# Gaps and strides in small VectorE operands, and one product moved to GpSimd

## The diff under test

The source of the one-hot comparison gets a gap after every 11 numbers; the scaled logits and their exponentials are stored with tiles innermost and read with a stride of 4; the slot, block and row numbers are every other element of a tile of 16 (they were read as 3 x 3 contiguous numbers); the product of variance and its inverse root moves from VectorE to GpSimd. A memset of `slot` and its count go.

```diff
-ODD = 3
+RUN = 11
...
-        iota_n = sb("iota_n", [P, NK], F16)
+        iota_n = sb("iota_n", [P, NK // RUN, RUN + 1], F16)
...
-        lm = sb("lm", [P, HT, E])
-        ex = sb("ex", [P, HT, E])
+        lm = sb("lm", [P, E, HT])[:].rearrange("p e t -> p t e")
+        ex = sb("ex", [P, E, HT])[:].rearrange("p e t -> p t e")
...
-        slot = sb("slot", [P, ODD * ODD])
-        sloti = sb("sloti", [P, ODD * ODD], I32)
-        bki = sb("bki", [P, ODD * ODD], I32)
-        rmi = sb("rmi", [P, ODD * ODD], I32)
-        rmf = sb("rmf", [P, ODD * ODD])
+        slot = sb("slot", [P, 2 * HT, 2])[:, :, 0]
+        sloti = sb("sloti", [P, 2 * HT, 2], I32)[:, :, 0]
+        bki = sb("bki", [P, 2 * HT, 2], I32)[:, :, 0]
+        rmi = sb("rmi", [P, 2 * HT, 2], I32)[:, :, 0]
+        rmf = sb("rmf", [P, 2 * HT])
...
-            iota(iota_n[:], [[1, NK]])
+            iota(iota_n[:], [[RUN, NK // RUN], [1, RUN + 1]])
...
                 pool.tensor_tensor(nm[:, here], ng[:, here], rs[:, here], ALU.mult).then_inc(nm_ok, 1)
+                pool.tensor_tensor(sd[:, here], ve[:, here], rs[:, here], ALU.mult).then_inc(sd_ok, 1)
...
-                pool.tensor_tensor(ex[:], base[:], lm[:], ALU.pow).then_inc(exr_ok, 1)
+                pool.tensor_tensor(ex, base[:], lm, ALU.pow).then_inc(exr_ok, 1)
...
-                dve.wait_ge(ln_r, u + 1)
-                dve.tensor_tensor(sd[:, here], ve[:, here], rs[:, here], ALU.mult).then_inc(sd_ok, 1)
                 dve.wait_ge(sc_mm, u + 1)
...
-                    dve.tensor_scalar(oh[:, u * HT + i, :], iota_n[:], i8f[:, i:i + 1], None, ALU.is_equal
-                                      ).then_inc(oh_ok, 1)
+                    dve.tensor_scalar(oh[:, u * HT + i, :].rearrange("p (a b) -> p a b", b=RUN), iota_n[:, :, 0:RUN],
+                                      i8f[:, i:i + 1], None, ALU.is_equal).then_inc(oh_ok, 1)
...
-                dve.tensor_tensor(lm[:], lm[:], wide(rs2[:]), ALU.mult).then_inc(lm_ok, 1)
+                dve.tensor_tensor(lm, lm, wide(rs2[:]), ALU.mult).then_inc(lm_ok, 1)
...
-                dve.tensor_tensor(xr[:, :, D:RW], ex[:], wide(sme[:]), ALU.mult).then_inc(rows_ok, 1)
+                dve.tensor_tensor(xr[:, :, D:RW], ex, wide(sme[:]), ALU.mult).then_inc(rows_ok, 1)
...
-                ranked(v, 2, dve.tensor_copy(sloti[:], odd(slot)))
+                ranked(v, 2, dve.tensor_copy(sloti, slot))
...
-                ranked(v, 3, dve.tensor_scalar(rmi[:], odd(sloti), P - 1, None, ALU.bitwise_and))
-                ranked(v, 4, dve.tensor_scalar(bki[:], odd(sloti), 7, None, ALU.logical_shift_right))
+                ranked(v, 3, dve.tensor_scalar(rmi, sloti, P - 1, None, ALU.bitwise_and))
+                ranked(v, 4, dve.tensor_scalar(bki, sloti, 7, None, ALU.logical_shift_right))
...
-                ranked(v, 5, dve.tensor_copy(rmf[:], odd(rmi)))
-                ranked(v, 6, dve.scalar_tensor_tensor(colf[:], ef[:].rearrange("p k t -> p (k t)"), float(T), bki[:, 0:2 * HT],
+                ranked(v, 5, dve.tensor_copy(rmf[:], rmi))
+                ranked(v, 6, dve.scalar_tensor_tensor(colf[:], ef[:].rearrange("p k t -> p (k t)"), float(T), bki,
                                                       ALU.mult, ALU.add))
```

More of the change, by code:

```diff
@@ L637, in weights @@
                 act.wait_ge(lm_ok, v + 1)
-                act.activation(ex[:], lm[:], ACT.Exp).then_inc(exr_ok, 1)
+                act.activation(ex, lm, ACT.Exp).then_inc(exr_ok, 1)
             def turns(u):
@@ L924, in scaled @@
                 dve.wait_ge(rs2_ok, v + 1)
-                dve.tensor_tensor(lm[:], g2[:], v8[:, :, 0:1].broadcast_to([P, HT, E]), ALU.subtract).then_inc(weigh, 1)
+                dve.tensor_tensor(lm, g2[:], v8[:, :, 0:1].broadcast_to([P, HT, E]), ALU.subtract).then_inc(weigh, 1)
                 dve.wait_ge(weigh, 4 * v + 1)
-                dve.tensor_tensor(lm[:], lm[:], wide(rs2[:]), ALU.mult).then_inc(lm_ok, 1)
+                dve.tensor_tensor(lm, lm, wide(rs2[:]), ALU.mult).then_inc(lm_ok, 1)
             def weighed(v):
@@ L931, in weighed @@
                 dve.wait_ge(exr_ok, v + 1)
-                dve.tensor_reduce(sme[:], ex[:], AX.X, ALU.add).then_inc(weigh, 1)
+                dve.tensor_reduce(sme[:], ex, AX.X, ALU.add).then_inc(weigh, 1)
                 dve.wait_ge(weigh, 4 * v + 2)
                 dve.reciprocal(sme[:], sme[:]).then_inc(weigh, 1)
-                dve.tensor_tensor(ex[:], ex[:], cnt[:], ALU.mult).then_inc(weigh, 1)
+                dve.tensor_tensor(ex, ex, cnt[:], ALU.mult).then_inc(weigh, 1)
                 dve.wait_ge(weigh, 4 * v + 4)
                 dve.wait_ge(rows_out, 32 + 16 * v)
-                dve.tensor_tensor(xr[:, :, D:RW], ex[:], wide(sme[:]), ALU.mult).then_inc(rows_ok, 1)
+                dve.tensor_tensor(xr[:, :, D:RW], ex, wide(sme[:]), ALU.mult).then_inc(rows_ok, 1)
             LINKS = 6
@@ L945, in ranked @@
                 dve.wait_ge(rt_l, LINKS * v + n)
-            def odd(t):
-                return t[:].rearrange("p (a b) -> p a b", b=ODD)
             def slots(v):
@@ L958, in slots @@
                 dve.wait_ge(sl_ok, 2 * v + 2)
-                ranked(v, 1, dve.tensor_reduce(slot[:, 0:2 * HT], pr[:].rearrange("p k t e -> p (k t) e"), AX.X, ALU.add))
-                ranked(v, 2, dve.tensor_copy(sloti[:], odd(slot)))
+                ranked(v, 1, dve.tensor_reduce(slot, pr[:].rearrange("p k t e -> p (k t) e"), AX.X, ALU.add))
+                ranked(v, 2, dve.tensor_copy(sloti, slot))
             def columns(v):
-                ranked(v, 3, dve.tensor_scalar(rmi[:], odd(sloti), P - 1, None, ALU.bitwise_and))
-                ranked(v, 4, dve.tensor_scalar(bki[:], odd(sloti), 7, None, ALU.logical_shift_right))
+                ranked(v, 3, dve.tensor_scalar(rmi, sloti, P - 1, None, ALU.bitwise_and))
+                ranked(v, 4, dve.tensor_scalar(bki, sloti, 7, None, ALU.logical_shift_right))
                 if v:
                     dve.wait_ge(tab_mm, v)
-                ranked(v, 5, dve.tensor_copy(rmf[:], odd(rmi)))
-                ranked(v, 6, dve.scalar_tensor_tensor(colf[:], ef[:].rearrange("p k t -> p (k t)"), float(T), bki[:, 0:2 * HT],
+                ranked(v, 5, dve.tensor_copy(rmf[:], rmi))
+                ranked(v, 6, dve.scalar_tensor_tensor(colf[:], ef[:].rearrange("p k t -> p (k t)"), float(T), bki,
                                                       ALU.mult, ALU.add))
@@ L1007, in _ @@
             dve.memset(du[:], 0.0).then_inc(consts, 1)
-            dve.memset(slot[:], 0.0).then_inc(consts, 1)
             dve.memset(base[:], math.e).then_inc(consts, 1)
@@ L1013, in _ @@
             dve.memset(xr[:], 0.0).then_inc(pad_ok, 1)
-            dve.wait_ge(consts, 14)
+            dve.wait_ge(consts, 13)
             def q_lows(u):
```

## The computation

```python
qp = einsum('bld,ed->ble', layernorm(x), Wq)
idx = argmax(einsum('bld,bmd->blm', qp, ctx), -1)     # one of 77 context rows for each row
mem = take_along_axis(ctx, idx[..., None], 1)
mk, mv = split(einsum('bld,ed->ble', mem, Wkv), 2, -1)
attn = softmax(einsum('bhld,bmd->bhlm', heads(qp), mk) * 0.25, -1)
x = x + einsum('bld,ed->ble', merge(einsum('bhlm,bmd->bhld', attn, mv)), Wc)

n = layernorm(x)
topk_w, sel = top_k(softmax(n @ router_w.T), 2)
combine = (one_hot(sel, 8) * topk_w[..., None]).sum(1)
h = einsum('td,eid->tei', n, w1)
x = x + einsum('tei,ehi,te->th', h[..., 512:] * silu(h[..., :512]), w2, combine)
```

## Where the time went without the edit

| | before |
|---|---|
| time, median of 3 runs (lowest, highest) | 353.85 us (352.81, 359.24) |
| the profiled execution: its time, its span | 353.84 us, 352.0 us |
| TensorE matmul busy | 323.9 us (92%) |
| VectorE busy | 192.2 us (55%) |
| ScalarE busy | 211.8 us (60%) |
| GpSimd busy | 193.1 us (55%) |
| chain that ended last | PE 67%, POOL 9%, DVE 7%, DMA 6%, issue 6%, ACT 3% |
| granted TensorE clock, mean | 0.986 |

### One profiled run, no edit

One profiled execution on the slowest core, in us unless ns is written; L12 is line 12 of the kernel. 1 busy time (PEld: TensorE's weight loads), 2 busy tenths in 40 slices (PEclk: granted clock), 3 DMA queues, 4 the chain that ended last, 5 costly groups with the idle time before them and its releaser, 6 DMA issues.

```text
span 352.0 us, 7569 instructions
## 1 busy us (share of the span) xinstructions
PE 323.9 (92%) x2324; PEld 221.7 (63%) x2325; DVE 192.2 (55%) x648; ACT 211.8 (60%) x380; POOL 193.1 (55%) x215
## 2 busy tenths in 40 slices
PE   7998989998988899999999999999999999999940
PEld 3855544454444545786767777777777777777730
DVE  3996865636769799787884333333333333333310
ACT  1927427876788693856655556666556665566620
POOL 3401637876868783656766555545555554555330
PEclk9999999999999999999999999999999999999995
DMA  8999535825254377925234432333332333333221
GB/s 239 373 386 387 189 108 163 242 78 181 76 164 151 124 226 242 299 64 153 47 92 64 73 63 49 59 52 53 61 59 34 58 61 61 61 48 51 39 30 15
DMA packets 35690, 43.77 MB, mean 124 GB/s; under 512 B 3312, under 2 KB 28272, under 8 KB 35664
## 3 DMA queue, kind: packets, MB, share of 16 engines
q1 hardware_dynamic: 27088, 32.58, 27.9%
q0 software_dynamic: 7488, 10.39, 18.3%
q10 hardware_dynamic: 1088, 0.46, 0.6%
HBM read 27.49 MB, written 15.93 MB: 123 GB/s over the span
## 4 chain that ended last, share of the span: by engine, by line
PE 67%; POOL 9%; DVE 7%; DMA 6%; issue 6%; ACT 3%; SPq 0%; POOLq 0%; ACTq 0%; DVEq 0%
PE ps L1633 28%; PE ps L1642 15%; POOL low L502 6%; DMA lows<-low 5%; PE ps L1649 5%; PE ps L1332 3%; PE ps L1458 2%; PE ps L1273 2%; PE ps L1618 2%; PE ps L1421 2%; PE ps L1319 2%; POOL ex L535 2%; PE ps L1405 1%; DMA out_x<-xn,idx 1%; ACT pT L623 1%
## 5 line engine op out<-in xcount | busy, mean ns | idle before, releaser
L1633 PE MATMUL ps<-W,kb 128*128 x312 | 95.9, 429 | 0.0
L502 POOL TENSOR_TENSOR low<-raw,W 128x256 bf16<-128x256 f32 x96 | 67.0, 731 | 39.4 <-ACT W L602 31.1
L542 POOL DMA_INDIRECT out_x<-xn,idx x39 | 61.8, 1585 | 46.3 <-ACT xn L721 25.4
L525 POOL DMA_INDIRECT X<-rows,idx x39 | 39.1, 1002 | 47.7 <-ACT xn L721 34.9
L1633 PEld LDWEIGHTS ps<-W,kb 128*128 128x128 f32 x312 | 56.0, 189 | 12.4
L1195 DVE TENSOR_TENSOR kb<-ps,mT 128x512 fp32r<-128x512 f32 x39 | 27.0, 692 | 58.6 <-ACT mT L733 58.5
L1191 DVE TENSOR_TENSOR uT<-uT,ps 128x512 f32<-128x512 f32 x39 | 26.8, 686 | 45.9 <-PE ps L1633 44.3
L1633 PE MATMUL ps<-W1lo,kT 128*128 x156 | 47.2, 384 | 0.0
L721 ACT ACTIVATE xn<-ps,X 128x256 f32<-128x256 f32 x39 | 18.5, 474 | 36.0 <-PE ps L1642 31.7
L711 ACT CAST kb<-ps 128x256 fp32r<-128x256 f32 x39 | 14.5, 373 | 38.0 <-PE ps L1618 34.7
L861 DVE TENSOR_REDUCE mx<-ps 128x8 f32<-128x616 f32 x32 | 25.3, 795 | 20.3 <-PE ps L1365 20.3
(11 more groups left out here) (202 smaller groups left out, 529.2 us busy)
## 6 DMA issues: line engine op xcount, KB each, us to landing
raw<-in_w SPq DMA_DIRECT2D x6, 1536.0 KB, 17.4
lows<-low SPq DMA_DIRECT2D x48, 128.0 KB
W1lo<-lows SPq DMA_DIRECT2D x8, 512.0 KB
raw<-in_w SPq DMA_DIRECT2D x6, 512.0 KB, 3.9
rows<-xr SPq DMA_DIRECT2D x4, 528.0 KB
X<-in_x SPq DMA_DIRECT2D x4, 512.0 KB, 7.2
out_x<-X SPq DMA_DIRECT2D x4, 512.0 KB, 3.3
pT<-lows SPq DMA_DIRECT2D x8, 256.0 KB, 4.4
```

What stands on the lines that cost most here:

```text
L502: op = pool.tensor_tensor(low[:, n % LR, part], raw[:, n + 2, part], W[:, n, part].bitcast(F32), ALU.subtract)
L525: pool.indirect_dma_start(out=xg[:, b % GR, :], out_offset=None, in_=rows[0:2 * QW, :] if b < EARLY else rows, in_offset=at_rows(b)).then_ ...
L542: pool.indirect_dma_start(out=out[0:2 * QW, :] if c < EARLY else out, out_offset=at_rows(c), in_=ob[:, c % GR, :], in_offset=None, compute ...
L1633: mm = pe.matmul(ps[:, f, :], part[:, c * P:(c + 1) * P], chunk(wts, e * WC1 + (2 * c + f)), start=(k == 0 and c == 0), stop=(k == 2 and c ...
```

## A guess before measuring

The prediction took TensorE to bound the kernel for its last 200 us. Its terms, 0.5 + 1.1 + 0.3 = 1.9 us less, some perhaps eaten by later waits, led to 352.2 us, range 350.0 to 355.0 us.

## Timing with the edit

Run time went down by 0.6%.

| | before | after |
|---|---|---|
| time, median of 20 runs each (lowest, highest) | 354.86 us (352.81, 359.24) | 353.20 us (351.74, 354.33) |
| the profiled execution: its time, its span | 353.84 us, 352.0 us | 354.33 us, 352.5 us |
| TensorE, VectorE, ScalarE, GpSimd busy | 323.9, 192.2, 211.8, 193.1 us | 323.8, 191.1, 211.9, 194.0 us |
| chain that ended last | PE 67%, POOL 9%, DVE 7%, DMA 6%, issue 6% | PE 66%, POOL 8%, DVE 8%, issue 6%, DMA 5% |

The ratio is 0.994 with a 95% interval of 0.9923 to 0.9958: 1.66 us less by the medians, small but clear of the noise. The highest time fell from 359.24 to 354.33 us, the lowest by only 1.1 us. The profiled execution of before was among its shortest and that of after the longest of its 20, so the two spans (352.0 and 352.5 us) say nothing of the difference.

A forecast was written before the change was run, and what follows sets the result against it.

The forecast's parts named there:

- the fourth block's pick of context rows: Fourth block's pick: four one-hot comparisons fall from 2.19 to 0.70 us, and VectorE gains the deviation product's 0.7 us.
- of these 2.2 us I let 0.5 us reach the end: Fourth block's pick: VectorE gains 1.5 us and 0.7 us; TensorE runs projections meanwhile, so 0.5 us counts.
- 1.1 us goes: Row, block and column numbers at 124 us: 1.6 us on the chain, about 0.16 us each without waits.
- the gaps and strides stop VectorE from waiting for GpSimd: Inference from operations on gapped sources (129-wide one-hots), which keep 0.28 to 0.35 us beside the same GpSimd work.
- Nearly all of it from the path: Row, block and column numbers at 124 us: nearly all of the 1.1 us saved was to come off the path.
- 0.3 us from logits and weights: Scaled logits and weights, ahead of GpSimd's powers: gain about 0.5 us once or twice, counted as 0.3 us.
- GpSimd's powers: GpSimd's two powers, 5.5 us, now read and write with strides; the risk was that each doubles.
- the way to 363 us: Strongest way to the other side: both GpSimd powers double from 5.5 us on the path, giving about 363 us.
- the four products: Products moved to GpSimd: cost it about 0.23 us each before its subtractions begin, counted as nothing.

## Looking back

### Why the prediction was right in its total and wrong in its terms

The forecast was 1.65 us less (353.85 to 352.2 us), with a range of 350.0 to 355.0 us; 1.66 us less was measured (354.86 to 353.20 us, ratio 0.994). The agreement is mostly luck. Of the 1.9 us that the forecast added up, 1.4 us came to nothing, the remaining term of 0.5 us was two to three times too small, and a further 0.6 to 0.7 us goes with TensorE's clock, which the forecast doesn't name.

- **The main cause.** The whole gain comes from two parts of the change, the gap in the source of the one-hot comparison and the product of variance and inverse root moved to GpSimd. With only these two the kernel took 353.15 us against 355.42 us (ratio 0.9943, interval 0.9922 to 0.9964), with the strides alone 356.10 us against 355.71 us (0.9994, 0.9963 to 1.0024). The gap alone gave 0.9968, the product alone 0.998, which is not clear of 1.
- **Right: the fourth block's pick of context rows.** Its four comparisons fell from 2.19 to 0.75 us beside GpSimd's subtractions, as forecast (0.70 us), and the product's 0.71 us left VectorE. The cast in front of them took 0.72 us in the trace of the change and 0.16 to 0.61 us in the others, by where in a GpSimd subtraction it started.
- **Wrong in size: "of these 2.2 us I let 0.5 us reach the end".** The kernel with these two parts alone was 0.57% faster, 2.0 us, and still 1.4 us faster when only executions with a high mean clock (0.984 or more) are compared. No trace shows where so much reaches the end. From the third block's scores to the exponentials that wait for the split weights, 27 to 86 us, the traces took 59.33 us before, 58.81 us with the change, but 59.42 us with the two parts alone.
- **Wrong: "1.1 us goes" at the row, block and column numbers.** They took 0.54, 0.52 and 0.59 us with the change. The step that failed is the inference that "the gaps and strides stop VectorE from waiting for GpSimd": the rows it rested on all had a gap, in rows of odd count, and none a mere stride. Eight numbers at a stride of 2 wait as nine contiguous ones do. With nine numbers as three gapped rows on one side and contiguous on the other, the row and block numbers took 0.15 and 0.17 us in the middle of a GpSimd subtraction. Even then the kernel was no faster than with the change (0.9947 to 0.994). "Nearly all of it from the path" was wrong as well, as far as that kernel's trace shows: its chain of waits runs over the heads, ScalarE and a gather there, a path about as long.
- **Wrong: 0.3 us from logits and weights.** The scaled logits took 0.77 and 0.66 us beside GpSimd, as before (0.74, 0.67): both sources of these operations are in SBUF, and they wait with a stride of 4 as they do when contiguous; at other times the stride costs 0.03 us each.
- **Right: GpSimd's powers** stay at 5.5 us with strided operands, so the way to 363 us did not open, and the four products cost GpSimd 0.20 us each before its subtractions begin (0.23 forecast).
- **Missing: TensorE's clock.** Of 70 executions of the kernel before, in three measurements, 34 had a mean granted clock under 0.984 and took 356.3 us in the mean; the other 36 took 354.6 us. Of 43 executions of the three kernels that have both the gap and the product, 1 was under 0.984; with the gap alone it was 3 of 12, with the product alone 2 of 11, with the strides alone 8 of 12. Compared with the kernel before measured beside it, the kernel with the two parts alone was 1.9 us shorter in the mean of all executions and 1.4 us among those at 0.984 or more; the whole change with slot numbers nine wide 1.6 and 0.9 us. So 0.6 to 0.7 us, 30 to 45% of the gain, goes with the clock, and the larger part with a shorter path. Traces show what an execution with a low clock loses: 2 to 4 us at 1.2 GHz in place of 2.4 GHz behind a long wait of TensorE, or several in a row, at 46 us or between 80 and 87 us. At 80 us TensorE waits for exponentials that ScalarE starts late, as it stands behind weight casts that wait for GpSimd (0.66 us ahead of the last one in the trace with 1.56 us), which has itself waited 3.67 us for its stores. That wait of TensorE was 1.29, 1.56 and 1.81 us in the three traces with the half clock behind it, and 0.62 to 1.26 us in five without; 1.26 and 1.29 us are too near to call the length alone decisive. Unused matmuls in the waits at 43 to 46 us alone left 4 of 11 executions low; with the wait at 80 us filled too, 1 of 12 was low, against 8 of 17 of the kernel before beside it. So the wait at 80 us is what these runs point to, on few executions. How the change works on the clock is open: the wait varies between executions by more than the change moves it.

Two rules bear on the terms. The Trainium skill, "SBUF — State Buffer", section "Who interferes with whom", says that VectorE and GpSimd share a pair of SBUF ports, which whoever comes first holds for its whole instruction; that VectorE needs the pair in a two-port mode (both ports for one source) or, against a GpSimd instruction that reads SBUF, with two SBUF inputs; and that otherwise it doesn't contend. The traces agree: 2.19 to 0.75 us for the first kind, 0.59 us unmoved for the second, and 0.17 to 0.19 us always for the products of ranks, whose second source is in PSUM. The Trainium skill, "VectorE: DVE Perf Modes", section "What auto-detection actually checks", has the two-port mode of one-source operations taken when source and destination have outermost dimensions that are both even or equal. That is what the layouts here show: 8 and 8 waits (0.54 us), 9 and 9 waits (0.55 us), 3 gapped rows against 9 contiguous is free (0.15 us), 7 gapped rows against 77 contiguous is free (0.19 us each).

What stays open is where the shorter path lies. At a mean clock of 0.984 or more the kernels with gap and product were 0.9 us (slot numbers nine wide) and 1.4 us (these two parts alone) shorter than the kernel before beside them, and no stage of the traces accounts for it. Each kernel has one trace. From 86 us to the end that trace took 265.5 us before, 266.2 us with the change and 267.6 us with the two parts alone, where the profiled executions of the last two were their kernels' longest: single traces differ there by more than the gain.

### What to carry to other kernels

Where small VectorE operations run beside GpSimd, look at the spread of one line's durations, not at its mean: the same comparison took 0.24 and up to 0.77 us. To free a one-source operation, make its source and destination split unlike, with an odd number of gapped rows on one side; the strides alone did nothing, and no layout tried here freed an operation with two SBUF sources (0.53 to 0.77 us beside GpSimd), while one with its second source in PSUM never waited (0.17 to 0.19 us).

Don't count what is freed as won: a path of equal length may stand behind, as it did behind the row and block numbers. Don't take the difference of two traces for the gain either: the 0.52 us between the traces of before and after did not come back in a third and a fourth. And when 0.5% is at stake, compare the mean granted clock of the executions too; here 30 to 45% of the gain went with a clock that fell less often.

### What was not expected of the hardware

TensorE's granted clock fell to 0.50 for 2 to 4 us in some executions of one and the same program and not in others, in a kernel that keeps TensorE 92% busy; 17 matmuls in place of 46 were done in 2 us. The three traced executions with it had a mean clock of 0.983, 0.978 and 0.983; executions of the kernel before under 0.984 took 1.7 us more than the others. In the traces it came behind waits of TensorE of 1.29, 1.56 and 1.81 us for another engine, whose length differs from execution to execution, and once behind three waits of 0.52 to 0.61 us close together.

Filling such waits with unused matmuls kept the clock in 11 of 12 executions, but cost as much (about 1.0 us) as it gave: 354.79 us against 354.76 us.
